# A token-embedding, spike-attention and top-2 expert tower: one list of 47 expert tiles, nine of them run during the last group's scatter

### Which function is being tuned?

```
h  = layer_norm(emb[x] + pos); y = conv3(h); h = layer_norm(a * sigmoid(g) + h)   # y = (a, g)
xn = layernorm(h)                                                               # attention
q, k, v = spike(xn @ Wq.T), spike(xn @ Wk.T), spike(xn @ Wv.T)                  # 0 or 1
h  = h + ((causal(q @ k.T) > 0.1) @ v)
xf = layernorm(h)                                                               # 16 experts, top 2
w, idx = top2(softmax(xf @ Wr + br)); w = w / sum(w)
o[e] = gelu(xf @ W1[e] + b1[e]) @ W2[e] + b2[e]
h  = h + xf + sum over the two chosen e of w[e] * o[e]
```

### What does the change do?

- Tiles are listed by the group in which they begin, not by expert. **LISTED** = 9 tiles are sure to be full before the last group's rows come (3072 rows over 16 experts leave at least 9 full tiles). They are listed from the counts of three groups, and all their steps stand in STAGES order through `TILE_AT`, among the last group's stages and scatter. The remaining 38 (**LATE**) are listed when the last group's slots are known, in the order of the group of their first row; at most **TILES** = 47 are needed.
- Listing works with one tile for each partition: DVE compares running page counts with the partition number (`pick_tiles`), PE spreads the result to the 16 partitions in which engines and the one-hot read it (`spread_list`), twice (`which` 0 and 1).
- All 47 tiles read their expert from a register. A tile has one PSUM bank for its turned rows, hidden layer and result: banks 1 to 3 in turn for the nine, seven banks for the rest. HB is 4.
- POOL keeps of a norm only the power; DVE makes the variance (in `layer_stats`) and the shift (`make_shift`). ACT loads the gelu table at the start, where it had loaded the table for tanh; the exponentials of the softmax go behind the tiles, on ACT, and the weights behind them on DVE.
- `base` is made in the front, from the transposes that the third norm needs anyway (`make_base`); the last group's is behind the nine tiles on DVE. The second transposes and the 24 warm-up matmuls are gone, as are four of the first eight.
- The end: once the first 39 tiles (**COVERED**) are placed, which hold all rows of the first three groups, SP loads those groups' rows; after the last tile SP loads one half of the fourth group and ACT's queue the other. DVE forms all products but the fourth group's second half (ACT).

```diff
-    FULL = TOPK * T // P
-    TILES = FULL + EXPERTS
+    BEFORE_LAST = TOPK * (T - N)
+    LISTED = -(-(BEFORE_LAST - EXPERTS * (P - 1)) // P)
+    TILES = (TOPK * T + EXPERTS * (P - 1)) // P
+    LATE = TILES - LISTED
+    COVERED = (BEFORE_LAST + EXPERTS * (P - 1)) // P
...
-                      scatter3=(64.3, 85.4, 98.1, 103.5),
+                      scatter3=(64.7, 80.0, 88.0, 106.5),
...
+        TILE_AT = (102.2, 103.5, 104.8, 106.8, 108.1, 109.3, 111.4, 112.6, 113.9)
+        TILE_AFTER = dict(load_expert=-1.2, copy_w1=-0.8, turn_x=0.0, evacuate_x=0.4, first=0.7, gelu=1.2, second=2.1,
+                          add_b2=2.7, place=3.2)
...
+            order += [(start + TILE_AFTER[step], j, step) for step in tiles for j, start in enumerate(TILE_AT)]
...
-            for step in range(TILES + max(TILE_STEPS.values())):
+            for step in range(LISTED, TILES + max(TILE_STEPS.values())):
...
+        EARLY_BANKS, LATE_BANKS = (1, 2, 3), (4, 5, 6, 0, 1, 2, 3)
...
                 if j == 0:
-                    sp.wait_ge(rows_out, 16 * TOPK * SEQS)
+                    sp.wait_ge(rows_out, 16 * TOPK * (SEQS - GS))
+                if j == LISTED:
+                    sp.wait_ge(last_out, 16 * TOPK * GS)
...
+            wait_placed(sp, COVERED)
+            for g in range(GROUPS):
+                if g == GROUPS - 1:
+                    wait_placed(sp, TILES)
+                for k, buf in ((0, work_a), (1, work_b)):
+                    if (g, k) != (GROUPS - 1, 1):
+                        sp.dma_start(by_seq(buf[:, g, :]), group_parts(k, g)).then_inc(parts_in[k][g], 16)
...
-                    mark(pool.tensor_scalar(var_eps[:, at, :], stats[:, at, :, 2], 1.0 / D, LN_EPS, ALU.mult, ALU.add))
-                    link(pool.tensor_scalar(minus[:, at, :], stats[:, at, :, 1], -1.0, None, ALU.mult))
-                    link(pool.tensor_tensor(root[:, at, :], var_eps[:, at, :], minus_half[:, 0:GS], ALU.pow))
-                    pool.tensor_tensor(shift[:, at, :], minus[:, at, :], root[:, at, :], ALU.mult).then_inc(root_of[which], 1)
+                    pool.tensor_tensor(root[:, at, :], var_eps[:, at, :], half, ALU.pow).then_inc(powers[which], 1)
...
+            act.wait_ge(shifted_ready, 1)
+            act.activation(exps[:], shifted[:], ACT.Exp)
+            act.activation(top_exps[:], top_shifted[:], ACT.Exp).then_inc(exp_ready, 1)
+            wait_placed(act, TILES)
+            act.dma_start(by_seq(work_b[:, GROUPS - 1, :]), group_parts(1, GROUPS - 1)).then_inc(parts_in[1][GROUPS - 1], 16)
...
+            def pick_tiles(upto, entries, which):
+                n = entries.shape[2] - 1
+                link(dve.tensor_scalar(entry_done[:, 0:n], upto, part_id[:], None, ALU.is_le))
+                link(dve.tensor_reduce(entry_at[:, which:which + 1], entry_done[:, 0:n], AX_X, ALU.add))
...
+            def make_base(g):
+                dve.wait_ge(xf_ready, GS * (g + 1))
+                dve.tensor_tensor(by_seq(base[:, g, :]), by_seq(bank[6][:]), stage[:, 0, g, :, 0:D],
+                                  ALU.add).then_inc(base_sum, 1)
...
-            for _ in range(WARM):
-                pe.matmul(bank[5][:], ident_b[:], ones_b[:].unsqueeze(1).broadcast_to([P, 4, P]), start=True, stop=True)
...
             def turn_x(j):
                 u = j % U
+                if j == LISTED:
+                    pe.wait_ge(thr_ready, GROUPS)
+                    pe.wait_ge(base_sum, GROUPS)
+                    pe.wait_ge(b1_ready, 1)
                 pe.wait_ge(xt_in[u], 16 * (j // U + 1))
-                if j >= XB:
-                    pe.wait_ge(t_xT, j - XB + 1)
-                pe.transpose(bank[j % XB][:, 0:P], xt[:, u, 0:D], ident[:]).then_inc(t_xT_psum, 1)
+                freed = bank_freed_by(j)
+                if freed is not None:
+                    pe.wait_ge(t_y, freed + 1)
+                pe.transpose(bank[bank_of(j)][:, 0:P], xt[:, u, 0:D], ident[:]).then_inc(t_xT_psum, 1)
```

More of the change, by code:

```diff
@@ L449, in place, with power @@
                                    ALU.mult).then_inc(place_ready, 1)
-            def inverse_root(which):
+            def power(which, half):
                 def run(g):
@@ L490, in _ @@
                     oob_is_err=False).then_inc(placed[u], 16)
-            pool.wait_ge(base_ready, 1)
-            for g in range(GROUPS):
-                pool.wait_ge(scaled_y, g + 1)
-                most = slice(0, (GS - 1) * P)
-                pool.tensor_tensor(work_d[:, g, most], work_c[:, g, most], base[:, g, most], ALU.add).then_inc(summed, 1)
+            front(W2=place, pow1=power(0, minus_half[:, 0:GS]), pow2=power(1, plus_half[:]), pow3=power(2, minus_half[:, 0:GS]),
+                  tiles=dict(place=place_rows), **scatter_of)
+            for j in range(LISTED, TILES):
+                place_rows(j)
         @block.scalar
@@ new lines, in keep_bias, with load_listed @@
+            def keep_bias(which):
+                tiles = lists(which)
+                n = tiles.stop - tiles.start
+                dve.wait_ge(b1_psum, which + 1)
+                dve.tensor_copy(tile_b1[:, tiles, :], bank[LIST_BANK[which]][:, 384:384 + 2 * n].rearrange("p (c j) -> p j c", c=2)
+                                ).then_inc(b1_ready, 1)
+            load_expert, expert_of = experts_of(dve)
+            def load_listed(j):
+                if j == 0:
+                    dve.wait_ge(tiles_ready, 1)
+                if j == LISTED:
+                    dve.wait_ge(tiles_ready, 2)
+                load_expert(j)
@@ new lines, in spread_list @@
+            def spread_list(which):
+                tiles = lists(which)
+                n = tiles.stop - tiles.start
+                pe.wait_ge(picked, which + 1)
+                for c, col in enumerate((entry_of[0:n, which, 0:1], tile_at[0:n, which:which + 1])):
+                    last = pe.matmul(bank[LIST_BANK[which]][0:EXPERTS, 256 + c * n:256 + (c + 1) * n], col.broadcast_to([n, EXPERTS]),
+                                     ident[0:n, 0:n], start=True, stop=True)
+                last.then_inc(spread_tiles, 1)
@@ new lines, in first_bias @@
+            def first_bias(which):
+                tiles = lists(which)
+                n = tiles.stop - tiles.start
+                if which == 0:
+                    pe.wait_ge(fb_in, 32)
+                pe.wait_ge(tiles_ready, which + 1)
+                for c in range(2):
+                    last = pe.matmul(bank[LIST_BANK[which]][:, 384 + c * n:384 + (c + 1) * n], fb1_rows[:, c * P:(c + 1) * P],
+                                     tile_onehot[:, tiles], start=True, stop=True)
+                last.then_inc(b1_psum, 1)
```

476 lines of the change are left out of this document (269 added, 207 removed).

### Where does the old version spend its time?

How to read it: one execution, slowest core, us unless ns; L and a number is a source line. 1 busy time by engine, 2 the same in 40 slices (tenths; PEclk the granted TensorE clock), 3 DMA queues, 4 the chain that set the end, 5 groups by cost and what they waited for, 6 DMA issues and landing times.

```text
span 196.3 us, 3247 instructions
## 1 busy us (share of the span) xinstructions
PE 143.9 (73%) x811; PEld 101.4 (52%) x811; DVE 86.3 (44%) x293; ACT 76.1 (39%) x228; POOL 109.2 (56%) x153
## 2 busy tenths in 40 slices
PE   5998799999898587833586089999999999900000
PEld 2444244646645564623452077877787999900000
DVE  4750304544936464662896115433433222200273
ACT  1503244172460540501221046566566777600520
POOL 7070031404468768777777108777777777774350
PEclk9999999999999655975589669999999999975555
DMA  4899999999999961011111123444443322000966
GB/s 128 304 392 386 321 370 388 383 389 386 383 388 330 313 251 49 14 55 45 43 55 47 49 56 97 114 121 104 107 112 101 117 70 53 18 9 7 264 182 195
DMA packets 28948, 35.31 MB, mean 180 GB/s; under 512 B 3019, under 2 KB 18551, under 8 KB 28804
## 3 DMA queue, kind: packets, MB, share of 16 engines
q1 hardware_dynamic: 26184, 30.78, 48.1%
q0 software_dynamic: 2560, 4.27, 6.8%
q10 hardware_dynamic: 188, 0.08, 0.2%
HBM read 11.35 MB, written 24.81 MB: 184 GB/s over the span
## 4 chain that ended last, share of the span: by engine, by line
PE 53%; POOL 15%; issue 10%; DVE 9%; DMA 7%; ACT 2%; SPq 1%; DVEq 0%; POOLq 0%; ACTq 0%
PE bank L1097 14%; PE bank L1087 11%; POOL slots L472 9%; PE bank L941 8%; POOL parts L486 4%; PE bank L1074 3%; DMA work_a<-parts 3%; PE bank L877 3%; PE bank L917 2%; PE bank L926 2%; PE bank L931 2%; DVE work_c L868 2%; POOL root L457 2%; PE bank L970 2%; PE bank L991 1%
## 5 line engine op out<-in xcount | busy, mean ns | idle before, releaser
L486 POOL DMA_INDIRECT parts<-work_d,xt x48 | 47.2, 983 | 23.7 <-DVE work_d L851 16.7
L472 POOL DMA_INDIRECT slots<-stage,slot_of x32 | 32.4, 1012 | 11.8 <-issue 11.8
L592 ACT ACTIVATE act_hT<-bank,tile_b 128x128 f32<-128x128 f32 x96 | 30.1, 364 | 19.5 <-PE bank L1087 19.3
L1097 PE MATMUL bank<-w_sb,act_hT 128*128 (+1 forms) x192 | 32.2, 290 | 1.5 <-ACT act_hT L592 0.2
L851 DVE TENSOR_TENSOR work_d<-bank,fb_bc 128x128 f32<-128x128 f32 x48 | 14.0, 292 | 35.9 <-PE bank L1097 35.9
L1097 PEld LDWEIGHTS bank<-w_sb,act_hT 128*128 128x128 f32 x192 | 25.3, 192 | 7.7 <-issue 7.2
L941 PE MATMUL bank<-x1T,convw_sb 128*128 128x512 f32 x48 | 22.0, 600 | 0.9 <-ACT x1T L539 0.9
L1087 PE MATMUL bank<-xtT,tile_w 128*128 128x128 f32 x128 | 20.7, 286 | 0.3 <-issue 0.3
L1074 PE MATMUL bank<-ident,xt 128*128 128x128 f32 x48 | 13.8, 287 | 6.2 <-DMA xt<-slots 6.2
L1087 PEld LDWEIGHTS bank<-xtT,tile_w 128*128 128x128 f32 x128 | 17.7, 200 | 0.7 <-issue 0.7
L582 ACT ACTIVATE xtT<-bank 128x128 f32<-128x128 f32 x48 | 13.3, 278 | 9.7 <-PE bank L1074 9.7
(11 more groups left out here) (190 smaller groups left out, 222.9 us busy)
## 6 DMA issues: line engine op xcount, KB each, us to landing
slots<-zero_rows SPq DMA_DIRECT2D x3, 4224.0 KB, 29.1
slots<-zero_rows SPq DMA_DIRECT2D x1, 5280.0 KB, 17.1
xt<-slots SPq DMA_DIRECT2D x48, 66.0 KB, 1.9
w_sb<-in_L_ffn_W_dram SPq DMA_DIRECT2D x1, 2048.0 KB, 16.7
fb_bc<-in_L_ffn_b_dram SPq DMA_DIRECT2D x1, 1024.0 KB, 6.4
work_b<-parts SPq DMA_DIRECT2D x4, 256.0 KB, 3.7
work_a<-parts SPq DMA_DIRECT2D x4, 256.0 KB, 5.8
out_dram<-work_c SPq DMA_DIRECT2D x4, 256.0 KB, 2.4
```

Source lines behind the costliest of these rows:

```text
L472: pool.indirect_dma_start(out=slots, out_offset=bass.IndirectOffsetOnAxis(ap=slot_of[:, g, k, s:s + 1].bitcast(U32), axis=0), in_=stage[:, ...
L486: pool.indirect_dma_start(out=parts, out_offset=bass.IndirectOffsetOnAxis(ap=xt[:, u, ROW_PLACE:ROW_PLACE + 1].bitcast(U32), axis=0), in_= ...
L592: last = act.activation(act_hT[:, b, c, :], bank[2 + b][:, c * P:(c + 1) * P], ACT.Gelu, bias=tile_b1[:, c, j:j + 1])
L1097: last = pe.matmul(bank[5 + j % 2][:, 0:D], act_hT[:, b, c, :], flat(w2_sb[:, expert_of(j), c, :]), start=(c == 0), stop=(c == 1))
```

### What were the times without the change?

| | |
|---|---|
| median of 3 runs | 199.35 us (198.75 to 199.7) |
| profiled execution | 198.07 us, its span 196.3 us |
| busy PE / DVE / ACT / POOL | 143.9 / 86.3 / 76.1 / 109.2 us |
| mean granted clock of PE | 0.858 |
| moved by DMA | 35.31 MB |

### What was expected?

POOL's row scatters and places were taken as the chain that bounds the kernel. From the profiled 198.07 us, less 12.1 (POOL) and 3.2 (tail), came 182.8; adding 1.28 to reach the median gave 184.0 us, range 179.0 to 190.5.

### Faster or slower?

Run time went down by 6.1%.

The changed kernel takes 187.93 us (median of four runs, 186.41 to 191.81) against 199.52 beside it: a ratio of 0.939, 95% interval 0.9285 to 0.9496. Run again with the last experiments it took 190.74 (188.29 to 194.04), a ratio of 0.9528 (0.9459 to 0.9597). The forecast was 184.0, its range 179.0 to 190.5. Its trace has a late start, to which the experiments come back.

The account below looks back on a forecast made before the run.

Parts of the forecast that it names:

- The two gains: Last place ending 12.1 us earlier, at 167.4, and a tail after it shorter by 3.2 us.
- All three signs of being wrong: POOL idle over 2 us in its places, clock of 0.50 past tile 3, or DVE waiting for a DMA in the tail.
- Taking them out costs nothing here: Ahead of the first tiles: removing 24 warm-up matmuls costs zero, since idling had already taken the raised clock back.
- I take 1.2 us: At the start: 1.2 us gained from four fewer warm-ups and some norm latency, ends 0 and 2.
- About 4 us of the gaps: POOL's stretch of 24 row scatters to group 2's last: today's gaps stay, counted at 4.2 us.
- Its rows are finished 4.3 later: First tile: rows finished at 103.5, 4.3 us after its first PE turn at 99.2; today 5.4.
- PE is at the low clock for its first 4 us, as today: Early tiles on PE: low clock for only the first 4 us, with tile 8 finished at about 114.3.
- rival A: Low clock through all early tiles: up to 2.3 us a tile, 7.5 us lost, 191.5 us in all; chance 0.12.
- Then at 1.3 a tile: Early tiles on PE after the low-clock start: 1.3 us each up to tile 8.
- The pipeline drains, 0.7 and 3.3: Between tiles 8 and 9: 0.7 us for the fourth group's sum, 3.3 for a tile's way; tile 9 placed at 118.5.
- 38 places at 1.287: POOL's places from tile 9 on: 1.287 us each with no idle, 38 left where there had been 48.
- The tail, 13.5: From last place to span's end: 13.5 us against 16.76, a gain of 3.2; ends 12 and 15.5.

Follow-up runs that it names:

- e8: Changed kernel with the first load and all nine early tiles held until the last group's rows are scattered: 197.89 us.
- e4: Changed kernel with the loads of the first three groups' results waiting for all 47 tiles, as before the change: 196.16 us, ratio 0.980.
- e6: Changed kernel with nine matmuls instead of five at the very start and three more ahead of the first convolution: 188.19 us, ratio 0.949.
- e3: Changed kernel with 20 matmuls nobody reads: 10 behind the last group's count, two behind each of the first five turns; 183.88 us, ratio 0.927.
- e1: Changed kernel with eight warm-up matmuls again instead of four ahead of the replicated root: 188.84 us, ratio 0.956.
- e7: Kernel before the change, with four warm-up matmuls instead of eight ahead of the replicated root: 198.85 us, ratio 0.9994.
- e2: Changed kernel with the last group's base ahead of tile 0 and first steps of tiles 9 to 13 between those of 6 to 8: 188.50 us.
- e10: e9 with e6's early matmuls at the start added: 175.52 us, ratio 0.883 to the kernel before.
- e12: Changed kernel with all of e10's matmuls that nobody reads, but its own order, base and three banks: 186.63 us, ratio 0.922.
- e5: Changed kernel with e2's base, e3's first ten matmuls, one order for all tiles, five early banks, last two scatters ahead of place 0: 176.25 us.
- e9: e5 with more unread matmuls in the third group's attention, behind the last group's count and around the first turns: 177.26 us, ratio 0.881.

### Why was the prediction right, and where it was not?

Faster by over 0.5%, and the time in the range: right, but narrowly and in part by luck. Places as POOL's chain from tile 9 on, an overlap that is worth something (e8) and a tail with three groups loaded early (e4) are what the runs show. The two gains did not come as forecast. In the profiled execution the last place ended at 179.62, in the kernel before at 179.54: nothing of the 12.1 us came, and the tail gave 6.3 for 3.2. (In e6, with an early start, it ended at 175.82.) The errors, 12.2 late to the last place and 3.0 early in the tail, in part cancel; executions near the median, 3.9 above the forecast, left no trace. The second series' median, 190.74, lies just above the range. All three signs of being wrong were there: POOL idle for 2.48 and 4.68 in its places, a clock that fell again at tile 9 (its first layer took 1.19 us, tile 8's 0.71), and DVE waiting 1.29 for a DMA in the tail. Point by point, on the profiled execution:

- *"Taking them out costs nothing here"* (the 24 matmuls ahead of the tiles): a step that failed. The row it rests on can't price this: in the kernel before, PE idled 5.74 us between those matmuls and the first turn. In e3 ten of 20 matmuls stand close ahead of the first turn, the clock is 1.00 from 100 us, and the stretch to place 9 is 2.8 us shorter. No run puts back the 24 as they were.
- *"I take 1.2 us"* (the start, with four of the first eight warm-ups gone): the start has two lengths, and the step had one. I put the first scatter at 53.5; it came at 54.4 to 55.5 in the quick profiles and at 60.38 in this one. In the median the four cost nothing (e1, e7); whether they decide between the two starts is open.
- *"About 4 us of the gaps"* among the 24 scatters: mis-sized. From 60.38 to the end of the 24th at 97.54 are 37.2 us where I had 41.3; one gap of 0.58 was left. In the kernel before the same stretch took 43.3 (54.66 to 97.94), so it is shorter by 6.1 with the norms' small operations off POOL; no run moves these alone. This hid most of the late start: PE's first turn at 101.86, 2.7 late.
- *"Its rows are finished 4.3 later"*: 7.0 (101.86 to 108.85). I took the second tile's turn off the way. But the table of biases for the later tiles stands ahead of the first layer (at 103.10, waiting for DVE), the second tile's first layer ahead of the second, and all ran at the low clock. Hence POOL's 4.01 for my 1.3. The low clock's part is 1.9 of the 7.0, by e3, which leaves 5.1.
- *"PE is at the low clock for its first 4 us, as today"*: a step that failed. It lasted to 112, ten us behind the first turn; PE, waiting between its steps, was busy for 1.74, 3.27 and 3.63 of each 4 us there. This is rival A's mechanism; A's time (191.5) came near the profiled one for the wrong sum, since A had neither a late start nor an empty pipeline.
- *"Then at 1.3 a tile"*: in PE's order tile 6's turn stands behind tile 5's second layer (118.03 behind 117.05), so the pipeline runs empty there a first time; e3, at the full clock, still has 2.29 ahead of place 6.
- *"The pipeline drains, 0.7 and 3.3", placed 0.6 after tile 8*: POOL waited 4.68, and 2.26 in e2, without the emptying. I had tile 8 ready 3.6 us before its place ended; POOL had no such backlog, so the whole way through showed.
- *38 places at 1.287*: exact, 48.87.
- *The tail, 13.5*: mis-sized at 10.5. I had DVE's last tile at the pace of POOL's places, from the premise that a tile whose expert is read from a register takes PE 1.29. It fell: DVE's results of tiles 9 to 18 come 1.13 apart (130.18 to 140.34), the last five 0.98. So DVE was done 5.5 us before the last place ended, and weights and products went beneath the places. Late last is the load of the fourth group: 1.2 from the last place's end to its issue, 3.9 to DVE's product, then ACT's products, the add and a store. In e4, without early loads, it is before's 16.8.

The rule weighed against the change (the Trainium skill, TensorE: Matmul & The Clock Gate, The HAM clock gate: the throttled state is the default and activity releases it) agrees with the traces here, 0.50 from 92 to 112 in the changed kernel and 1.00 at 100 in e3; I read it as priced at zero. It was not, for the tiles. The drain at a table switch that the Trainium skill states (ScalarE: Activation LUTs, What ACT_TABLE_LOAD costs) did not show: the load begins at 172.88, 0.02 behind the activation before it, and takes 1.28, off the path.

### What carries over to other kernels?

When work is moved forward into a sparse stretch, price it with the dependences and the clock of that stretch, not with those of the dense loop it came from: nine tiles that cost 1.29 in the loop cost some 2.1 each (109.13 to 126.07 less two row scatters of 1.27, and the 4.68 behind them, for nine). Price what is taken out in the order that the change makes, not by a wait that the change takes away. Keep one order for all tiles; a second, tighter order at the head empties the pipeline ahead of tiles 6 and 9, and with its three banks and its late base it cost 10 us here (e10 against e12). Follow each engine's lead at the end of a loop: an engine ahead of the bound one has already started the tail.

### What was not expected of the hardware?

The same program has two starts, with TensorE's first convolution at 5.39 or up to 8.38 us for 12 matmuls, although the clock column reads 1.00 in both (12 to 28 us): there only the durations tell. The clock can fall in a stretch of short waits (64 to 72 us in e5, PE busy 2.59 and 2.82 of each 4 us) and then stay at 0.50 for 8 us of work that the profile shows unbroken; the scatter behind it came 2.87 us late. A few matmuls that nobody reads, put into those waits, held it: 1.00 from 60 to 80 us in all three profiles that have them (e9, e10, e12), and in none of the other eleven. Further on, in an order that empties the pipeline, it fell all the same (e12, 0.50 from 120 to 124).
